# Spline blocks and expert routing: table copies moved to GpSimd, router loaded in an earlier stage, routing in two banks

**Profile.** How to read it: one execution, slowest core, us unless ns; L and a number is a source line. 1 busy time by engine, 2 the same in 40 slices (tenths; PEclk the granted TensorE clock), 3 DMA queues, 4 the chain that set the end, 5 groups by cost and what they waited for, 6 DMA issues and landing times. The chain is left out here.

```text
span 1221.2 us, 26717 instructions
## 1 busy us (share of the span) xinstructions
PE 863.2 (71%) x8367; PEld 675.5 (55%) x8367; DVE 696.8 (57%) x1599; ACT 472.4 (39%) x1032; POOL 608.1 (50%) x925
## 2 busy tenths in 40 slices
PE   5898998998976734999538986153356677677661
PEld 5777777776754523999525553020245555555540
DVE  1555465555455475666347775857455666666652
ACT  0333333333333222444213332440146666666651
POOL 2567567567566126777377761510314444444321
PEclk9989899989886555999868787555555555555555
DMA  7422323323300500333621110020288888888865
GB/s 260 151 87 110 118 84 114 118 79 118 115 3 1 192 1 20 92 95 93 163 81 32 35 27 2 0 71 0 67 174 202 207 205 208 208 209 209 203 161 155
DMA packets 94033, 136.46 MB, mean 112 GB/s; under 512 B 12561, under 2 KB 80705, under 8 KB 85153
## 3 DMA queue, kind: packets, MB, share of 16 engines
q1 hardware_dynamic: 69840, 78.13, 20.8%
q10 hardware_dynamic: 15248, 39.52, 13.4%
q0 software_dynamic: 8896, 18.24, 6.3%
HBM read 117.56 MB, written 18.22 MB: 111 GB/s over the span
## 5 line engine op out<-in xcount | busy, mean ns | idle before, releaser
L499 PE MATMUL pa_tokens<-pa_w_patch,pa_x 128*128 128x128 f32 x1216 | 178.4, 293 | 12.4 <-DMA pa_x<-in_x_tail 12.4
L499 PEld LDWEIGHTS pa_tokens<-pa_w_patch,pa_x 128*128 128x128 f32 x1216 | 154.7, 200 | 26.0 <-issue 22.4
L2022 POOL DMA_INDIRECT y_rows<-bl_y,sp_to_row x66 | 67.4, 1021 | 173.4 <-ACTq L2145 134.5
L2118 ACT COPY bl_table<-tables 128x768 bf16 x132 | 99.9, 828 | 47.8 <-PE bl_ps_looked_up L2239 27.0
L282 POOL TENSOR_TENSOR tables<-pa_tables_parts,unit_mask 128x256 bf16 (+1 forms) x192 | 113.7, 618 | 0.0
L1003 POOL DMA_INDIRECT ex_xring<-xn_rows,ex_from_row x80 | 85.3, 1066 | 28.6 <-issue 23.8
L2229 PE MATMUL bl_ps_y<-bl_wu,bl_hsT 128*64 128x128 f32 x264 | 37.0, 433 | 76.1 <-ACT bl_hsT L2132 76.1
L2068 DVE TENSOR_REDUCE bl_looked<-bl_ps_looked_up 128x128 f32<-128x384 f32 x132 | 72.8, 556 | 29.0 <-PE bl_ps_looked_up L2239 28.1
L1222 POOL DMA_INDIRECT at_got<-picked_y,dest_row x66 | 69.2, 1049 | 35.3 <-issue 18.3
L2062 DVE TENSOR_SCALAR bl_hot<-bl_cells,bl_grid 128x2048 bf16<-128x2048 bf16 x66 | 46.7, 750 | 61.0 <-DMA bl_cells<-cells 57.6
L2239 PEld LDWEIGHTS bl_ps_looked_up<-bl_table,bl_hot 128*64 128x64 bf16 x2112 | 61.3, 155 | 34.9 <-issue 21.4
(11 more groups left out here) (353 smaller groups left out, 1987.3 us busy)
## 6 DMA issues: line engine op xcount, KB each, us to landing
pa_x<-in_x SPq DMA_DIRECT2D x32, 1152.0 KB, 4.9
bl_cells<-cells ACTq DMA_DIRECT2D x33, 1024.0 KB, 7.7
bl_wu<-in_spline_wu SPq DMA_DIRECT2D x132, 65.0 KB
bl_wd<-in_spline_wd SPq DMA_DIRECT2D x132, 64.0 KB
picked_y<-ex_yring SPq DMA_DIRECT2D x40, 128.0 KB, 2.2
at_wd<-in_wd_sums SPq DMA_DIRECT2D x1, 4096.0 KB, 13.8
ex_w_all<-in_expert_w SPq DMA_DIRECT2D x1, 3600.0 KB, 13.3
xn_rows<-ex_xn SPq DMA_DIRECT2D x3, 704.0 KB, 7.2
```

The lines of the kernel that those rows point to most:

```text
L499: mm = nc.tensor.matmul(ps_tok[:, t * D:(t + 1) * D], x_patch[t][:, c, :], w_patch[:, c, :], start=(c == 0), stop=(c == PC - 1))
L2022: pool.indirect_dma_start(out=y_rows, out_offset=bass.IndirectOffsetOnAxis(ap=to_row[:, c:c + 1], axis=0), in_=y[z][:, pair, :], in_offset ...
L2118: nc.scalar.copy(table[b][z][:].rearrange("p q n c -> p (q n c)"), tables[:, ts[b]].rearrange("p q n c u -> p (q n c u)")).then_inc(s_tab, 1)
```

**Timings so far.**

| what | value |
|---|---|
| time, median of 3 | 1222.32 us (1222.27 to 1223.74) |
| profiled execution: time / span | 1223.33 us / 1221.2 us |
| mean granted TensorE clock | 0.716 of full speed |
| busy PE / DVE / ACT / POOL | 863.2 / 696.8 / 472.4 / 608.1 us |
| ACT table copies of the spline stage | 132 of 828 ns, 99.9 us |
| DMA moved | 136.46 MB, mean 112 GB/s |

**Reference program.**

```python
logits = einsum('btd,ed->bte', x, router_w) + router_b      # top 2 of 8 experts per token
topk_val, topk_idx = top_k(logits, 2)
...
h = einsum('nd,nhd->nh', xf, Wd[tidx])                      # tidx: one of 64 tiles per token
hn = sigmoid(h)
idx = clip((hn * 16).astype(int32), 0, 15)
base = take_along_axis(spline_bases[tidx], idx[..., None], -1)[..., 0]
slope = take_along_axis(spline_slopes[tidx], idx[..., None], -1)[..., 0]
hs = base + slope * (hn * 16 - idx)
y = einsum('nh,ndh->nd', hs, Wu[tidx]) * scale[tidx][:, None]
```

**Patch.** The copies of the tables move from ScalarE to GpSimd, as 32-bit words, two quads ahead. The router's weights and bias are loaded in the patch stage. The trios go through two PSUM banks, one copy per trio, with the next trio turned before the last is scored. In the one-hot pieces, the part that GpSimd made is made by VectorE.

```diff
             def take_tables(p):                       # now on gpsimd; removed from scalar
+                z = p % RING
+                ts = tiles_of(mybir.EngineType.Pool, p)
+                pool.wait_ge(s_look, p * 2 + 2)
+                for b in range(QUAD):
+                    pool.tensor_copy(table[b][z][:].rearrange("p q n c -> p (q n c)").bitcast(U32),
+                                     tables[:, ts[b]].rearrange("p q n c u -> p (q n c u)").bitcast(U32))\
+                        .then_inc(s_tab, 1)
-            for p in range(AHEAD + 3):
+            for p in range(AHEAD):
+                gather(p)
+            take_tables(0)
+            take_tables(1)
+            for p in range(AHEAD, AHEAD + 3):
                 gather(p)
             for p in range(QUADS):
                 z = p % RING
                 if p + AHEAD + 3 < QUADS:
                     gather(p + AHEAD + 3)
+                if p + 2 < QUADS:
+                    take_tables(p + 2)
...
@@ patch_attention, scalar
-            act.dma_start(b_out[:], row_bc(a["bo"])).then_inc(s_w2, 16)
+            for dst, src in [(b_out[:], row_bc(a["bo"])), (routing[0][:], a["router"]),
+                             (routing[1][:], row_bc(a["router_b"]))]:
+                act.dma_start(dst, src).then_inc(s_w2, 16)
@@ experts, tensor
+                def turn(i):
+                    pe.wait_ge(s_xn, (i + 1) * TRIO)
+                    if i >= 2:
+                        pe.wait_ge(s_xT, i - 1)
+                    for j in range(TRIO):
+                        mm = nc.tensor.transpose(ps_x[i % 2][:, j * P:(j + 1) * P], xn[:, i * TRIO + j, :], ident[:])
+                    mm.then_inc(s_xT_ps, 1)
...
+                turn(0)
+                for i in range(TRIOS):
+                    if i + 1 < TRIOS:
+                        turn(i + 1)
+                    score(i)
@@ experts, vector, per piece (removed from gpsimd)
+                    ch.mark(dve.tensor_tensor(at_line[n % 2][:], ..., ALU.is_equal))
+                    dve.wait_ge(s_column, n + 1)
+                    ch.sync()
+                    dve.tensor_tensor(holds[n % 2][:, :, 1, :], at_column[n % 2][:],
+                                      tile_no[:, k, t:t + CUT, None].to_broadcast([P, CUT, SLOTS]),
+                                      ALU.mult).then_inc(s_line, 1)
@@ experts, scalar
+                for i in range(TRIOS):
+                    act.wait_ge(s_xT_ps, i + 1)
+                    if i >= 2:
+                        act.wait_ge(s_logit, i - 1)
+                    nc.scalar.copy(xTs[i % 2][:], ps_x[i % 2][:, 0:TRIO * P]).then_inc(s_xT, 1)
```

More of the change, by code:

```diff
@@ L98, in tile_statistics, with patch_attention @@
         ch.mark(ch.eng.bn_stats(stats[:, t, :], x[:, t, :]))
-def patch_attention(nc, resid, ident, a, tables, unit_mask, s_turns, token_stats):
+def patch_attention(nc, resid, ident, a, routing, tables, unit_mask, s_turns, token_stats):
     with ExitStack() as ctx:
@@ L306, in _ @@
             norm_scale(2)
-            pool.wait_ge(s_w2, 16)
+            pool.wait_ge(s_w2, 48)
             pool.wait_ge(s_xn, 1)
@@ L671, in norm_statistics, with experts @@
                                     op0=ALU.mult, op1=ALU.add)
-def experts(nc, resid, ident, a, s_turns, stats, routed, picks):
+def experts(nc, resid, ident, a, routing, s_turns, stats, routed, picks):
     xn_rows, picked_y = routed
@@ L698, in sem @@
                 return prep.enter_context(nc.semaphore(name))
-            ps_x = [prep.enter_context(nc.psum_tensor(f"ex_ps_x{j}", [P, 512], F32)) for j in range(TRIO)]
+            ps_x = [prep.enter_context(nc.psum_tensor(f"ex_ps_x{b}", [P, 512], F32)) for b in range(2)]
             ps_l = prep.enter_context(nc.psum_tensor("ex_ps_logits", [P, 512], F32))
@@ L704, in experts @@
             ps_list = prep.enter_context(nc.psum_tensor("ex_ps_list", [P, 512], F32))
-            router = sb("ex_router", [P, EXPERTS])
-            rb = sb("ex_router_bias", [P, EXPERTS])
+            router, rb = routing
             mean, var, veps, root, rstd, t0, t1 = (
@@ L710, in experts @@
             xn = sb("ex_xn", [P, TILES, D])
-            xTs = [sb(f"ex_xTs{j}", [P, P]) for j in range(TRIO)]
+            xTs = [sb(f"ex_xTs{b}", [P, TRIO * P]) for b in range(2)]
             logits, second, eq, pick1, pick2 = (
@@ L736, in experts @@
             PIECES = [(k, t) for k in range(PICKS) for t in range(0, TILES, CUT)]
-            s_router = sem("ex_router_loaded")
             s_dve = sem("ex_dve_chain")
@@ L757, in experts @@
             s_part = sem("ex_parts_held")
-            s_tile = sem("ex_tiles_held")
             s_list = sem("ex_list_in_psum")
@@ L763, in _ @@
             def _(sp):
-                sp.dma_start(router[:], a["router"]).then_inc(s_router, 16)
-                sp.dma_start(rb[:], row_bc(a["router_b"])).then_inc(s_router, 16)
                 sp.dma_start(w_all[:], a["expert_w"]).then_inc(s_w, 16)
@@ L797, in _ @@
                 pool.wait_ge(s_const, 11)
[L798 to L804, removed]
             @block.vector
@@ L816, in _ @@
                                           ALU.subtract, ALU.mult).then_inc(s_xn, 1)
-                dve.wait_ge(s_logit, TILES + TRIO)
+                dve.wait_ge(s_logit, TRIOS)
                 dve.wait_ge(s_const, 11)
-                dve.wait_ge(s_router, 32)
                 def wide(x):
@@ L876, in _ @@
                         dve.wait_ge(s_part, n - 1)
-                        dve.wait_ge(s_tile, n - 1)
+                        dve.wait_ge(s_list, n - 1)
                     dve.tensor_tensor(at_column[n % 2][:], column_no[:, None, :].to_broadcast([P, CUT, SLOTS]),
@@ L880, in _ @@
                                       ALU.is_equal).then_inc(s_column, 1)
[L881 to L885, removed]
+                    ch.mark(dve.tensor_tensor(at_line[n % 2][:], line_no[:, None, :].to_broadcast([P, CUT, P]),
+                                              low[:, k, t:t + CUT, None].to_broadcast([P, CUT, P]), ALU.is_equal))
+                    dve.wait_ge(s_column, n + 1)
[3 more added lines that the diff above has]
+                                      ALU.mult).then_inc(s_line, 1)
                 dve.wait_ge(s_list, len(PIECES))
@@ L919, in _, with score @@
             def _(pe):
[L920 to L923, removed]
+                def turn(i):
[5 more added lines that the diff above has]
+                    mm.then_inc(s_xT_ps, 1)
+                def score(i):
+                    pe.wait_ge(s_xT, i + 1)
                     for j in range(TRIO):
                         t = i * TRIO + j
[L926 to L933, removed]
+                        mm = nc.tensor.matmul(ps_l[:, t * EXPERTS:(t + 1) * EXPERTS], xTs[i % 2][:, j * P:(j + 1) * P],
+                                              router[:], start=True, stop=True)
+                    mm.then_inc(s_logit, 1)
+                turn(0)
[3 more added lines that the diff above has]
+                    score(i)
                 pe.wait_ge(s_const, 11)
@@ L946, in _ @@
                     pe.wait_ge(s_part, n + 1)
-                    pe.wait_ge(s_tile, n + 1)
                     for c in range(CUT):
@@ L2008, in gather, with take_tables @@
                         .then_inc(s_ldx[z], 16)
-            for p in range(AHEAD + 3):
+            def take_tables(p):
+                z = p % RING
[10 more added lines that the diff above has]
+            for p in range(AHEAD, AHEAD + 3):
                 gather(p)
@@ L2112, in _ @@
             act.sem_inc(s_free, RING)
[L2114 to L2119, removed]
             def normed(p, z):
@@ L2174, in step @@
                     store_cells(p + AHEAD, z(AHEAD))
-                if there(p, 2, known):
-                    take_tables(p + 2, z(2))
             for p in range(AHEAD + 1):
@@ L2187, in _ @@
             turned_position(0, 0)
-            take_tables(0, 0)
-            take_tables(1, 1)
             in_turns(act, step)
@@ L2302, in _ @@
                 dve.tensor_reduce(unit_mask[:], ident[:].rearrange("p (g u) -> p u g", u=HG), AX_X, ALU.add)
+        routing = [ctx.enter_context(nc.sbuf_tensor(n, [P, EXPERTS], F32)) for n in ("router", "router_bias")]
         with nc.cleanup_on_exit():
-            patch_attention(nc, resid, ident, a, tables, unit_mask, s_turns, stats)
+            patch_attention(nc, resid, ident, a, routing, tables, unit_mask, s_turns, stats)
         with ExitStack() as mid:
@@ L2308, in build @@
                      *(mid.enter_context(nc.sbuf_tensor(f"pick_w{k}", [P, TILES], F32)) for k in range(PICKS)))
-            experts(nc, resid, ident, a, s_turns, stats, routed, picks)
+            experts(nc, resid, ident, a, routing, s_turns, stats, routed, picks)
             attention(nc, resid, ident, a, s_turns, stats, wd_sum, routed, picks)
```

**Effect.** The edit saved 2.3% of the run time.

The changed kernel takes 1196.6 us (median of four; the three that the comparison uses are 1191.3, 1195.1 and 1198.1 us; one disturbed run is left out of it) against 1223.0 us; the ratio is 0.9765, interval 0.9742 to 0.9789. The forecast was 1196 us. The profiled execution took 1191.34 us, its span is 1189.6 us, 31.6 us shorter than before.

What follows compares the result with a forecast made beforehand. The prediction took the spline stage's loop of two quads as the bound, with DMA limiting the gain. 1222.3 - 27 (spline steps) + 4 (opening) - 3.5 (routing) = 1196 us, range 1180 to 1216.

Steps and rivals of the forecast that it cites:

- the loop of two quads: Spline stage: spread, look-up, turned hs, matmul, scaling, next spread; without ScalarE's table copies it loses 2.83 us, 1.4 per quad.
- The rival: Spline stage: GpSimd's four copies take 3.1 us, its 10.2 us per quad set the step, about 1253 us; slower given 0.11.
- The spline steps: Spline stage: step falls from 9.19 to about 8.35 us, 0.85 us x 32 quads = 27 us gained.
- The step of 8.35 us: Spline stage: estimated step after the change, above 7.8 us because that would need DMA 0.98 busy.
- DMA's 7.6 us per step: Spline stage: DMA 0.83 busy in a 9.19 us step, so not all of the 1.4 us per quad comes back.
- The opening: Start of the splines: gathers from the fourth quad on stand behind two quads of table copies; 4 us lost, a guess.
- The routing: Routing: two banks hide TensorE's 0.40 us wait per trio for ScalarE's copy; at most 4.4 us, 3.5 counted.
- the one-hots: Routing: moving GpSimd's part of the one-hot pieces to VectorE was counted as zero.

**Why the prediction held, and which of its steps missed.**

**The main cause.** Before, ScalarE copied four tables (3.03 us) ahead of the turned hs in every step, and a loop of two quads stood behind it: the spread of a quad's cells is issued and lands, look-up, turned hs, output matmul and scaling follow, and then ScalarE issues the spread two quads on. TensorE waited 37.3 us in 140 for the turned hs. With the copies on GpSimd this wait is gone, the step in the middle of the stage fell from 9.21 to 8.47 us, and the spline stretch from 295.5 to 275.3 us, 20.2 of the span's 31.6. With the table copies alone moved, the kernel took 1208.3 us (1222.2 beside it) and the stretch was 15.9 us shorter. The forecast named this wait, and it holds. The place in ScalarE's order sets what the copies cost: with them left on ScalarE but put behind the spread, the kernel took 1260.2 us, as TensorE then waited 4.1 us a step for the turned position. Whether ScalarE has a place where they cost nothing wasn't tried.

**The cap.** Freed of the wait, the loop of two quads would have given a step of 7.8 us (9.19 less half of 2.83); the forecast took 8.35, since DMA was already 0.83 busy. The 2.83 us was the longest of these waits, their mean was 2.5. The step came out at 8.47 us, with DMA 0.95 busy. The forecast had the traffic but not the second thing that holds the step: ScalarE issues a spread only when the store of its cells has landed, and that store stands behind the spread before it. After the change ScalarE issued a spread 1.8 us (median) after the scaled outputs, against 0.36 before. With the store put ahead of the spread this fell to 0.8 us and the step to 8.18 us, with DMA 0.99 busy; the time, 1190.6 us, is not clear of the changed kernel's. The traffic's share shows on top of that: with three quarters of the weight rows not loaded as well, the step fell from 8.18 to 7.70 us and the time to 1172.6 us. (With the rows alone left out it was 8.03 us and 1180.2 us.) With the gathers issued earlier instead, and the store left behind the spread, DMA rose to 1.00 and the time did not move (1196.5 us); a full DMA and the store's wait both stood there, and that run does not part them. DMA and the store are not the only limits: all three edits together came down to 7.60 us and 1167.2 us with DMA 0.85 busy. What stands next is open.

**GpSimd.** The rival was that GpSimd copies at the rate of its two-operand work, 3.1 us a quad, and sets the step. That would have made 10.2 us of work per quad, with register reads in it that no row gives. A copy took 547 ns, 2.2 us a quad, and GpSimd was busy 102.6 us in 140, 6.2 us a step. It still waited 22.7 us in those 140 for ScalarE, and with the copies cut to 8 of 384 words the kernel took 1203.1 us, no less.

**The steps that missed.** Three terms of the sum were mis-sized, and their errors nearly cancel.
- The spline steps: 27 us forecast, 20.2 in the profile. The step of 8.35 us left out the store behind the spread, and took DMA's 7.6 us per step as fixed, which came to 8.0. And I gave the gain to 32 quads: between 930 and 1125 us 23 steps gained 0.74 us each, 17 us, and the quads at the ends gave 3.
- The opening: 4 us lost by a guess, 0.3 us gained. The guess was that the first spread waits for gathers behind two quads of copies. It waits for weights: the hidden matmul of the third quad stood for them 4.86 us before and 5.06 us after.

```profile
884.38 1.94 PE L2212 MATMUL bl_ps_h<-bl_xT,bl_wd 128*128 128x64 f32 x8 [4.86 <-DMA bl_wd<-in_spline_wd]
```

```profile
873.64 1.94 PE L2211 MATMUL bl_ps_h<-bl_xT,bl_wd 128*128 128x64 f32 x8 [5.06 <-DMA bl_wd<-in_spline_wd]
```

- The routing: 3.5 us for the trios (the groups of three token tiles that are turned and scored together), with 3.1 measured, and nothing for the one-hots, with 1.8 measured (a piece went from 3.98 to 3.70 us). VectorE's equality op took 2.53 us beside GpSimd's part before and 1.07 alone; that pays for the part that it took over.

The sum of the parts is 25.4 us in the profile (20.2, 4.9 and 0.3) and 26.5 in the forecast; the median moved by 26.4. That it fits so closely is chance: the three executions behind the ratio lie 7 us apart.

**What to carry to other kernels.**

Look in an in-order engine for work that nobody needs yet and that stands ahead of something in the loop; moving it to another engine is worth at most what the loop waits for it, and moving it to another place on the same engine can be worse, so follow every later instruction of that engine to its reader. Before counting the whole of such a gain, multiply the DMA share by the step: at 0.84 busy, with all loads kept, about a tenth of the step was had at most (9.21 to 8.18 us). And ask what the shorter loop runs into next; here it was a small store queued behind a 1 MB transfer, and taking away another wait, for the gathered tokens, only gave the time to the next one.

**What the runs showed of the hardware.**

GpSimd's copies slow VectorE where they overlap. First with the table copies whole, then with all but the first three quads' copies cut to 8 of 384 words, in 960 to 1100 us (line, operation, count, busy us, mean ns, idle before):

```profile
L2078 DVE TENSOR_REDUCE bl_looked<-bl_ps_looked_up 128x128 f32<-128x384 f32 x65 | 35.8, 551 | 17.8 <-PE bl_ps_looked_up L2238 17.6
...
L2051 DVE TENSOR_SCALAR bl_r<-bl_r 128x256 f32<-128x256 f32 x16 | 11.5, 721 | 0.0
L2060 DVE TENSOR_TENSOR bl_at<-bl_r,bl_above 128x256 bf16<-128x256 f32 x17 | 11.4, 668 | 0.0
```

```profile
L2079 DVE TENSOR_REDUCE bl_looked<-bl_ps_looked_up 128x128 f32<-128x384 f32 x66 | 36.5, 553 | 17.0 <-PE bl_ps_looked_up L2239 16.3 <-issue 0.4
...
L2061 DVE TENSOR_TENSOR bl_at<-bl_r,bl_above 128x256 bf16<-128x256 f32 x16 | 6.7, 419 | 0.0
...
L2052 DVE TENSOR_SCALAR bl_r<-bl_r 128x256 f32<-128x256 f32 x17 | 5.5, 322 | 0.0
```

The scalar op went from 322 to 721 ns and the two-input op from 419 to 668, while the reduction out of PSUM stayed at 553 and 551. The kernel with the short copies was no faster (1203.1 us). The Trainium skill, page "SBUF — State Buffer", section "Who interferes with whom", says that VectorE shares a pair of SBUF ports with GpSimd, that an instruction with two SBUF inputs and one in a two-port mode contend for it, and that a reduction does not; the numbers agree.

The 768 table values of bf16 took ScalarE 828 ns; GpSimd copied the same bytes, as 384 32-bit words, in 547.

DMA time per step is no constant. The same transfers, 1.9 MB a step, took 7.7 us of DMA time a step before and 8.0 after. What lengthened it is not shown: closer packing does not explain it by itself, as the kernel with ScalarE's copies behind the spread took 8.0 too, in a step of 10.44 us. The Trainium skill, page "DMA: Bandwidth & Descriptors", section "Issuing engines are not separate DMA queues", says that transfers started by ScalarE, SyncE and GpSimd run on the same 16 DMA engines and interleave; that fits the step falling from 8.18 to 7.70 us when, with the store ahead of ScalarE's spread, three quarters of the weight rows that SyncE loads were left out.
